# The last layer's identity part turned on VectorE and through DRAM in place of TensorE transposes

## The chip, the cores and the metric

One core of a Trainium2 chip runs the kernel. The metric is the device time of one execution in microseconds (us); the time of the kernel before is the median of 3 runs.

## The reference

`x` is 2048 x 256, `adj` 2048 x 2048, both float32. Seven products with `adj` are made, six in the first part and one (of 256 columns, so two of 128) in the second:

```python
h = jnp.maximum(_layernorm(x, axis=-1), 0.0)
x = x + _L0_gnn_ref(h, adj, W1, ..., W6)      # six times z = relu(adj @ (z @ W))
h = jnp.maximum(_layernorm(x, axis=-1), 0.0)
adj_hat = adj + jnp.eye(n)
degree = adj_hat.sum(axis=1)
d = degree ** (-0.5)
adj_norm = d[:, None] * adj_hat * d[None, :]
x = x + relu(adj_norm @ h @ W)
```

`adj_hat` is `adj` plus the identity. With `y = d * h`, the last part is `relu(d * ((adj @ y + y) @ W))`: the `+ y` is the identity part that this case is about.

## The kernel before, in words

`adj` lies in SBUF as two float16 halves, `at_hi` and `at_lo`, transposed. A product of 128 feature columns with all nodes is made of units: one unit gives 128 features x 512 nodes (`IT`) in one PSUM bank, from 16 chunks `j` of 128 nodes, three matmuls a chunk (lines 986 to 988, `products`). The 2048 nodes are four groups of 512 (`G` = 4), each of four chunks of 128 (`CG` = 4). The names in the profile are `z_hi` and `z_lo` for the halves of `z` and of the first 128 features of `y`, and `ring` for a buffer that holds many things: the halves of the last 128 features of `y` (`y1`), `pT`, `gT`, `tmp` and `yI` among them.

The order of each engine is written out by hand, and semaphores join the engines. In the last layer TensorE does, for group `it`, `unit(7)` (features 0 to 127, PSUM bank 0) and `unit(8)` (features 128 to 255, bank 1). A unit has slots: `{5: f}` runs `f` ahead of chunk 5. In group 0 both units are cut in an early part (chunks 0 to 11) and a late part (12 to 15), since the last chunks of `y` come late.

The product comes out with features on the partitions, so the identity part has to be turned from nodes x features to features x nodes. Before, this is done so:

- ScalarE, `identity(it)` (lines 456 to 461): four activations write `y32`, 128 nodes x 4 chunks x 256 features in float32 (the memory of `z_hi`, second half).
- TensorE, `y_transposed(it)` (lines 1152 to 1161): eight 128 x 128 transposes of `y32` into PSUM `work`.
- ScalarE, `identity_copy(it)` (lines 464 to 469): two activations copy `work` to `yI`, 128 features x 2 halves x 512 nodes.
- VectorE, `a_plus_i(it, h)` (line 872): `gsrc[h] = acc * sc7 + yI[:, h]`. It raises `t_ready`.
- ScalarE, `g_high(it, h)` (line 474), then VectorE, `g_low(h)` (line 818): the two float16 halves of `gsrc[h]`, raising `g_hi` and `g_split`.
- TensorE, `last_product(it, h)` (lines 1033 to 1035): twelve matmuls with `W`.
- ScalarE `result_relu` (line 482), VectorE `result` (line 881), and SyncE (SP) stores the group (line 268).

On TensorE every group but the first begins with a wait for half `h` = 0 of the group before, since its `unit(7)` overwrites bank 0:

```python
for it in range(1, G):
    pe.wait_ge(t_ready, 4 * 5 + 2 * it - 1)
    if it == 1:
        unit(7, bank(0), IT, {2: lambda: last_product(0, 0), 5: lambda: last_product(0, 1),
                              10: lambda: y_transposed(1)})
    else:
        unit(7, bank(0), it * IT, {6: lambda: last_product(it - 1, 1), 10: lambda: y_transposed(it)})
    unit(8, bank(1), it * IT, {7: lambda: next_first_product(it)})
```

`next_first_product(it)` is `last_product(it, 0)` behind a wait for `result_relu`.

Of the kernel before, what the change touches and what calls it, by code (L numbers as in the profile page):

```python
# [23 lines left out]
P = 128  # L24
F32 = mybir.dt.float32
# [4 lines left out]
ACT = mybir.ActivationFunctionType  # L30
# [12 lines left out]
def adjacency_net(nc, x, adj, adj_t, w1, w2, w3, w4, w5, w6, w7, out):  # L43
    N, D = x.shape
    NC = N // P
    H = w1.shape[1]
    Q = w3.shape[1]
    IT = 512
    G = N // IT
    CG = IT // P  # L50
# [6 lines left out]
    with ExitStack() as ctx:  # L57
# [3 lines left out]
        def sem(name):  # L61
            return ctx.enter_context(nc.semaphore(name))
# [6 lines left out]
        z_lo = sb("z_lo", [P, 2, NC, P], F16)  # L69
# [4 lines left out]
        eye = sb("eye", [P, P], F32)  # L74
# [53 lines left out]
        def flat(t, i, dt):  # L128
            return t[:, i, :, :].rearrange("p c f -> p (c f)").bitcast(dt)
# [15 lines left out]
        tmp = ring[:, 1, IT:IT + CG * D].rearrange("p (c f) -> p c f", c=CG)  # L145
        y32 = flat(z_hi, 1, F32).rearrange("p (c f) -> p c f", c=CG)
        yI = ring[:, 0, CG * D:CG * D + 2 * IT].rearrange("p (h n) -> p h n", h=2)
        y1 = ring[:, 2, :].bitcast(F16).rearrange("p (s c f) -> p s c f", s=2, c=NC)

        def abs_of(c):  # L150
# [8 lines left out]
        work = ctx.enter_context(nc.psum_tensor("work", [P, G, IT], F32))  # L159
# [42 lines left out]
        t_ready = sem("t_ready")  # L202
# [13 lines left out]
        x_relu = sem("x_relu")  # L216
        x1_done = sem("x1_done")
        yI_done = sem("yI_done")
        yt_mm = sem("yt_mm")
        yI_copied = sem("yI_copied")  # L220
        gw_mm = sem("gw_mm")
        o_relu = sem("o_relu")
        o_done = sem("o_done")
# [6 lines left out]
        @block.sync  # L230
        def _(sp):
            def load_x(p):
                a, b = (0, pieces[1][1]) if p == 0 else pieces[p + 1]
                sp.dma_start(xs[:, a:b, :], x_v[:, a:b, :]).then_inc(x_in[p], 16)

            def load_columns(c):
                sp.dma_start(ring[:, c % CG, :], adj_t[c * P:(c + 1) * P, :]).then_inc(row_in[c % CG], 16)

            load_x(0)
            sp.dma_start(W1, w1.rearrange("(h p) n -> p h n", p=P)).then_inc(w_first, 16)  # L240
            sp.dma_start(ring[:, 0, 0:N // 2], adj_t[0:P, 0:N // 2]).then_inc(left_in, 16)
            sp.dma_start(ring[:, 0, N // 2:N], adj_t[0:P, N // 2:N]).then_inc(row_in[0], 16)
            load_x(1)
            load_columns(1)
            load_x(2)
            load_columns(2)
            for dst, src in ((W2, w2), (W3, w3), (W5, w5), (W4[0:Q, :], w4), (W4[Q:P, :], w4)):
                sp.dma_start(dst, src).then_inc(w_in, 16)
            load_columns(3)
            load_x(3)  # L250
            load_x(4)
            sp.dma_start(w6s[:, :], w6).then_inc(w_late, 16)
            for c in range(CG, NC):
                sp.wait_ge(l1_mm, c - CG + 1)
                sp.wait_ge(a_lo, c - CG + 1)
                load_columns(c)
            sp.wait_ge(tab_mm, G)
            sp.dma_start(w7s[:, :, :], w7.rearrange("(h p) n -> p h n", p=P)).then_inc(w_late, 16)
            sp.wait_ge(acc_done, G)
            sp.wait_ge(a_lo, NC)  # L260
            for b in range(NC):
                if b >= 2:
                    sp.wait_ge(deg_row, b - 1)
                sp.dma_start(again[b % 2], adj[b * P:(b + 1) * P, :]).then_inc(again_in[b % 2], 16)
            stores = [CG * g for g in range(G)] + [NC - 2, NC - 1, NC]
            for c, d in zip(stores, stores[1:]):
                sp.wait_ge(o_done, d)
                sp.dma_start(out_v[:, c:d, :], xs[:, c:d, :]).then_inc(stored, 16)
            sp.wait_ge(stored, 16 * (len(stores) - 1))
# [67 lines left out]
        def _(act):  # L337
# [118 lines left out]
            def identity(it):  # L456

                if it > 0:
                    act.wait_ge(yt_mm, it)
                for c in range(CG):  # L460
                    last = normed(y32[:, c:c + 1, :], it * CG + c, rstd_i, nbias_i)
                last.then_inc(yI_done, 1)

            def identity_copy(it):

                act.wait_ge(yt_mm, it + 1)
                for h in range(2):
                    last = nc.scalar.activation(yI[:, h, :], work[:, h, :], ACT.Copy)
                last.then_inc(yI_copied, 1)

            def g_high(it, h):

                act.wait_ge(t_ready, 4 * 5 + 2 * it + h + 1)
                nc.scalar.activation(gT[:, h, 0, :], gsrc[h], ACT.Copy).then_inc(g_hi, 1)
# [9 lines left out]

            act.wait_ge(x1_done, G)
            identity(0)
            identity_copy(0)
            act.wait_ge(z_split, 4 * 6)
            g_high(0, 0)
            for it in range(1, G):  # L490
                g_high(it - 1, 1)
                identity(it)
                result_relu(it - 1)
                identity_copy(it)
                g_high(it, 0)
            result_relu(G - 1)

# [2 lines left out]
        def _(dve):  # L500
# [315 lines left out]
            def g_low(h):  # L816

                nc.vector.tensor_tensor(gT[:, h, 1, :], gsrc[h], gT[:, h, 0, :], ALU.subtract).then_inc(g_split, 1)
# [47 lines left out]
            def a_plus_i(it, h, parts=1):  # L866

                dve.wait_ge(acc_done, it * 2 + (4 * 6 + h + 1))
                dve.wait_ge(yI_copied, it + 1)
                for q in range(parts):  # L870
                    at = slice(q * IT // parts, (q + 1) * IT // parts)
                    nc.vector.scalar_tensor_tensor(out=gsrc[h][:, at], in0=acc[:, h * IT + at.start:h * IT + at.stop],
                                                   scalar=sc7[:, 0:1], in1=yI[:, h, at], op0=ALU.mult,
                                                   op1=ALU.add).then_inc(t_ready, 1)

            def result(it):

                for c in range(CG):
                    dve.wait_ge(o_relu, it * CG + (c + 1))
                    k = bass.ds(it * CG + c, 1)  # L880
                    nc.vector.tensor_tensor(xs[:, k, :], xs[:, k, :], tmp[:, c:c + 1, :], ALU.add).then_inc(o_done, 1)

            with dve.Fori(0, G - 1) as it:
                for h in range(2):
                    a_plus_i(it, h)
                    dve.wait_ge(g_hi, it * 2 + (4 + h + 1))
                    g_low(h)
                result(it)
            a_plus_i(G - 1, 0)
            dve.wait_ge(g_hi, 4 + 2 * G - 1)  # L890
# [6 lines left out]
        def _(pe):  # L897
# [92 lines left out]
            def unit(l, out_, i, slots={}, z_count=None, js=range(NC)):  # L990

                for j in js:
                    if z_count and j % CG == 0:
                        pe.wait_ge(z_split, z_count + j // CG)
                    if j in slots:
                        slots[j]()  # L1000
                    done = products(l, out_, j, i, first=j == 0, last=j == NC - 1)
                if js[-1] == NC - 1:
                    done.then_inc(acc_done, 1)
# [15 lines left out]
            def bank(it):  # L1019
                return acc[:, bass.ds(it * IT, IT)]  # L1020
# [128 lines left out]
                pe.wait_ge(x_relu, it - 1)  # L1149
                unit(6, bank(it), it * IT, slots(6, it - 1, 6))  # L1150

            def y_transposed(it):

                pe.wait_ge(yI_done, it + 1)
                if it > 0:
                    pe.wait_ge(yI_copied, it)
                for h in range(2):
                    for c in range(CG):
                        last = nc.tensor.transpose(work[:, h, c * P:(c + 1) * P], y32[:, c, h * P:(h + 1) * P],  # L1159
                                                   eye[:, :])  # L1160
                last.then_inc(yt_mm, 1)

            def last_product(it, h):

                pe.wait_ge(g_split, it * 2 + (4 + 1 + h))
                for c in range(CG):
                    done = halves_product(last4[c], h, c, w7_halves[:, :, h], start=h == 0, stop=h == 1)
                    if h == 1:
                        done.then_inc(gw_mm, 1)
# [18 lines left out]
            unit(7, bank(0), 0, {5: last_small}, z_count=4 * 5 + 1, js=early)  # L1188
            unit(8, bank(1), 0, js=early)
            pe.wait_ge(x_relu, G)  # L1190
            y_transposed(0)
            pe.wait_ge(z_split, 4 * 6)
            unit(7, bank(0), 0, js=late)
            unit(8, bank(1), 0, js=late)
            for it in range(1, G):
                pe.wait_ge(t_ready, 4 * 5 + 2 * it - 1)
                if it == 1:
                    unit(7, bank(0), IT, {2: lambda: last_product(0, 0), 5: lambda: last_product(0, 1),
                                          10: lambda: y_transposed(1)})
                else:  # L1200
                    unit(7, bank(0), it * IT, {6: lambda: last_product(it - 1, 1), 10: lambda: y_transposed(it)})
                unit(8, bank(1), it * IT, {7: lambda: next_first_product(it)})
            very_last_product()

# [20 lines left out]
```

## Time and profile before

| what | us |
|---|---|
| median of 3 runs (380.18 to 381.0) | 380.19 |
| the profiled execution, its own time | 379.74 |
| its span in the trace | 377.9 |
| TensorE (PE) busy | 370.0 (98%) |
| VectorE (DVE) busy | 152.1 (40%) |
| ScalarE (ACT) busy | 150.2 (40%) |
| GpSimd (POOL) busy | 44.9 (12%) |

### The profile page before, as it was taken

How to read it: one execution, taken by the hardware profiler on the slowest of the kernel's cores; microseconds unless marked ns; L12 is line 12 of the kernel's file. 1: busy time of each engine (PE TensorE's matmuls, PEld its weight loads, DVE VectorE, ACT ScalarE, POOL GpSimd, SP SyncE). 2: the span in 40 equal slices, each digit the busy share in tenths (PEclk: the TensorE clock that was granted, in tenths of full speed). 3: DMA queues.
4: the chain of work that ended last, by engine and by line, in shares of the span. 5: the costliest groups of instructions: out<-in, count | busy, mean ns of one | idle time of the engine just before them, and what ended most of it. 6: DMA issues, size and time to landing. Idle time of an engine off the chain costs nothing.

```text
span 377.9 us, 5004 instructions
## 1 busy us (share of the span) xinstructions
PE 370.0 (98%) x1858; PEld 188.4 (50%) x1860; DVE 152.1 (40%) x335; ACT 150.2 (40%) x185; POOL 44.9 (12%) x100
## 2 busy tenths in 40 slices
PE   7999999999999999999999999999999999999995
PEld 6554545365555445444454444544555555555552
DVE  2688998698111132321151541055653311311112
ACT  2899899960443253433320000123134420411401
POOL 2435755200000000000003001011101000000000
PEclk9999999999999999999999999999999999999999
DMA  7996676415345565334000000000000010010101
GB/s 227 385 322 232 232 254 232 173 29 222 110 150 186 222 232 215 114 125 188 18 2 0 0 0 2 0 0 2 1 0 0 3 55 2 0 55 2 55 2 56
DMA packets 10323, 38.77 MB, mean 103 GB/s; under 512 B 960, under 2 KB 6080, under 8 KB 6336
## 3 DMA queue, kind: packets, MB, share of 16 engines
q1 hardware_dynamic: 10304, 38.51, 28.4%
q8 instruction: 13, 0.21, 0.2%
q14 instruction: 6, 0.05, 0.0%
HBM read 36.41 MB, written 2.10 MB: 102 GB/s over the span
## 4 chain that ended last, share of the span: by engine, by line
PE 77%; ACT 8%; DVE 4%; DMA 4%; issue 4%; POOL 3%; SPq 1%; DVEq 0%; ACTq 0%
PE acc L986 18%; PE acc L988 18%; PE acc L987 18%; PE acc L1012 6%; DMA ring<-in_adj_t 4%; PE acc L1015 3%; ACT at_hi L359 3%; PE acc L1026 3%; ACT at_lo L352 3%; PE acc L934 1%; DVE at_lo L584 1%; PE acc L1063 1%; PE work L1046 1%; PE work L1159 1%; POOL colz L300 1%
## 5 line engine op out<-in xcount | busy, mean ns | idle before, releaser
L986 PE MATMUL acc<-at_lo,z_hi 128*128 128x512 f16 (+1 forms) x256 | 97.0, 379 | 0.0
L987 PE MATMUL acc<-at_hi,z_lo 128*128 128x512 f16 (+1 forms) x256 | 97.0, 379 | 0.0
L988 PE MATMUL acc<-at_hi,z_hi 128*128 128x512 f16 (+1 forms) x256 | 97.0, 379 | 0.0
L584 DVE SCALAR_TENSOR_TENSOR at_lo<-ring,ascale,at_hi 128x2048 f16<-128x2048 f32 x16 | 37.5, 2347 | 7.2 <-ACT at_hi L359 7.0
L988 PEld LDWEIGHTS acc<-at_hi,z_hi 128*128 128x128 f16 x256 | 25.0, 98 | 30.2
L986 PEld LDWEIGHTS acc<-at_lo,z_hi 128*128 128x128 f16 x256 | 25.2, 98 | 28.1 <-issue 0.7
L987 PEld LDWEIGHTS acc<-at_hi,z_lo 128*128 128x128 f16 x256 | 25.0, 98 | 27.9 <-issue 0.3
L359 ACT ACTIVATE at_hi<-ring,ascale 128x2048 f16<-128x2048 f32 x16 | 31.8, 1992 | 2.2 <-POOL ascale L304 2.2
L1012 PE MATMUL acc<-at_hi,z_hi 128*128 128x512 f16 x128 | 30.8, 380 | 0.0
L409 ACT ACTIVATE ring<-ring 128x2048 f32<-128x2048 f32 x16 | 30.4, 1901 | 0.2 <-DMA ring<-in_adj 0.2
L934 PE MATMUL acc<-ring,z_lo 128*128 128x512 f32 x64 | 29.4, 597 | 0.8 <-DMA ring<-in_adj_t 0.6
L934 PE MATMUL acc<-ring,z_hi 128*128 128x512 f32 x64 | 29.1, 599 | 0.2 <-DMA ring<-in_adj_t 0.2
L352 ACT ACTIVATE at_lo<-ring 128x2048 bf16<-128x2048 f32 x14 | 26.6, 1902 | 4.3 <-DMA ring<-in_adj_t 4.2
L402 ACT ACTIVATE z_hi<-acc,mm 128x512 f16<-128x512 f32 (+1 forms) x12 | 7.4, 616 | 43.3 <-PE acc L1026 36.1
L615 DVE SCALAR_TENSOR_TENSOR zT<-acc,tabrow 128x512 f32<-128x512 f32 (+1 forms) x12 | 8.3, 689 | 40.5 <-PE acc L988 40.0
L986 PE MATMUL acc<-at_lo,ring 128*128 128x512 f16 x64 | 24.3, 379 | 0.0
L987 PE MATMUL acc<-at_hi,ring 128*128 128x512 f16 x64 | 24.3, 379 | 0.0
L988 PE MATMUL acc<-at_hi,ring 128*128 128x512 f16 x64 | 24.3, 379 | 0.0
L1012 PEld LDWEIGHTS acc<-at_hi,z_hi 128*128 128x128 f16 x128 | 12.0, 100 | 15.6 <-issue 4.6
L934 PEld LDWEIGHTS acc<-ring,z_lo 128*128 128x128 f32 x64 | 11.6, 190 | 13.4 <-issue 11.3
L934 PEld LDWEIGHTS acc<-ring,z_hi 128*128 128x128 f32 x64 | 11.5, 190 | 13.1 <-issue 11.9
L402 ACT ACTIVATE z_hi<-work,mm 128x512 f32 x4 | 2.8, 688 | 35.4 <-PE work L1051 35.4
(192 smaller groups left out, 404.0 us busy)
## 6 DMA issues: line engine op xcount, KB each, us to landing
ring<-in_adj SPq DMA_DIRECT2D x16, 1024.0 KB, 4.8
ring<-in_adj_t SPq DMA_DIRECT2D x15, 1024.0 KB, 4.8
xs<-in_x SPq DMA_DIRECT2D x3, 512.0 KB, 10.7
out<-xs SPq DMA_DIRECT2D x3, 512.0 KB, 2.9
ring<-in_adj_t SPq DMA_DIRECT2D x2, 512.0 KB, 6.6
xs<-in_x SPq DMA_DIRECT2D x2, 256.0 KB, 5.2
w7s<-in_L_gnn_W SPq DMA_DIRECT2D x1, 256.0 KB, 3.1
out<-xs SPq DMA_DIRECT2D x1, 256.0 KB, 2.1
```

The lines of the kernel that those rows point to most:

```text
L352: nc.scalar.activation(abs_of(c), ring[:, c % CG, :], ACT.Abs, accum_out=rowsum[:, c:c + 1]).then_inc(abs_done, 1)
L359: nc.scalar.activation(at_hi[:, c, :], ring[:, c % CG, :], ACT.Copy, scale=ascale[:, c:c + 1]).then_inc(a_hi, 1)
L402: nc.scalar.activation(z_hi[:, l % 2, bass.ds(it * CG, CG), 0:width], z_bank(l, it, width), ACT.Copy, scale=mm[:, l + 1:l + 2]).then_inc(z ...
L409: nc.scalar.activation(again[b % 2], again[b % 2], ACT.Copy, accum_out=degree[:, b:b + 1]).then_inc(deg_row, 1)
L584: nc.vector.scalar_tensor_tensor(out=at_lo[:, c, :], in0=ring[:, c % CG, :], scalar=ascale[:, c:c + 1], in1=at_hi[:, c, :], op0=ALU.mult, ...
L934: return nc.tensor.matmul(acc[:, it * IT:(it + 1) * IT], z1_of(c), ring[:, c % CG, it * IT:(it + 1) * IT], start=c == 0, stop=c == NC - 1)
L986: nc.tensor.matmul(out_, zh, b, start=first, stop=False)
L987: nc.tensor.matmul(out_, zl, a, start=False, stop=False)
L988: return nc.tensor.matmul(out_, zh, a, start=False, stop=last)
L1012: nc.tensor.matmul(out_, z_hi[:, (l - 1) % 2, j, :], at_hi[:, j, i], start=j == 0, stop=False)
L1015: done = nc.tensor.matmul(out_[half, :], z_hi[:, (l - 1) % 2, j, 0:Q], at_lo[:, j, i], start=False, stop=j >= NC - 2)
L1026: last = nc.tensor.matmul(acc[:, bass.ds(it * IT + c * width, width)], zT[:, c * P:(c + 1) * P], w, start=True, stop=True)
```

## The change

The eight transposes of each group go. VectorE turns the 32 x 32 blocks of `y32` in place of them (`turned_blocks`: one instruction a group over 128 x 1024 float32), which puts every block's features on 32 partitions but leaves the blocks where they were. SyncE then sends the result out to a DRAM tensor `y_rows` with four DMAs (one for each 32 partitions; 128 rows of 1 KB in each), waits for them, and reads it back with eight DMAs, one for each 32 partitions and each half of `yI`: 32 partitions x 16 runs of 32 floats, which is 512 runs of 128 bytes in a DMA. `identity_copy` goes too. `identity(it + 1)` now stands ahead of `g_high(it, 1)` on ScalarE, and VectorE's loop over the groups is written out.

```diff
+        y_turned = flat(z_lo, 1, F32).rearrange("p (c f) -> p c f", c=CG)
+        y_rows = nc.dram_tensor("y_rows", (G, 32, NC, 2, CG, 32), F32, kind="Internal").ap()
...
+            def blocks_out(it):
+
+                sp.wait_ge(y_blocks, it + 1)
+                for a in range(CG):
+                    sp.dma_start(y_rows[it, :, a:NC:CG, :, :, :].rearrange("j c h b i -> j c (h b i)"),
+                                 y_turned[a * 32:a * 32 + 32, :, :]).then_inc(y_out, 16)
+
+            def rows_in(it):
+
+                sp.wait_ge(y_out, 16 * CG * (it + 1))
+                if it > 0:
+                    sp.wait_ge(t_ready, 4 * 5 + 2 * it)
+                for b in range(CG):
+                    for h in range(2):
+                        sp.dma_start(yI[b * 32:b * 32 + 32, h, :].rearrange("j (c i) -> j c i", i=32),
+                                     y_rows[it, :, :, h, b, :]).then_inc(yI_in, 16)
+
+            blocks_out(0)
+            rows_in(0)
+            for k, (c, d) in enumerate(zip(stores, stores[1:])):
+                if k + 1 < G:
+                    blocks_out(k + 1)
+                    rows_in(k + 1)
                 sp.wait_ge(o_done, d)
                 sp.dma_start(out_v[:, c:d, :], xs[:, c:d, :]).then_inc(stored, 16)
...
             def identity(it):
 
                 if it > 0:
-                    act.wait_ge(yt_mm, it)
+                    act.wait_ge(y_blocks, it)
...
             act.wait_ge(x1_done, G)
             identity(0)
-            identity_copy(0)
             act.wait_ge(z_split, 4 * 6)
             g_high(0, 0)
             for it in range(1, G):
+                identity(it)
                 g_high(it - 1, 1)
-                identity(it)
                 result_relu(it - 1)
-                identity_copy(it)
                 g_high(it, 0)
             result_relu(G - 1)
...
             def a_plus_i(it, h, parts=1):
 
                 dve.wait_ge(acc_done, it * 2 + (4 * 6 + h + 1))
-                dve.wait_ge(yI_copied, it + 1)
+                dve.wait_ge(yI_in, 16 * 2 * CG * (it + 1))
...
+            def turned_blocks(it):
+
+                dve.wait_ge(yI_done, it + 1)
+                if it > 0:
+                    dve.wait_ge(y_out, 16 * CG * it)
+                nc.vector.transpose(y_turned, y32).then_inc(y_blocks, 1)
...
-            with dve.Fori(0, G - 1) as it:
+            turned_blocks(0)
+            for it in range(G - 1):
                 for h in range(2):
                     a_plus_i(it, h)
                     dve.wait_ge(g_hi, it * 2 + (4 + h + 1))
                     g_low(h)
+                    if h == 0:
+                        turned_blocks(it + 1)
                 result(it)
...
             pe.wait_ge(x_relu, G)
-            y_transposed(0)
             pe.wait_ge(z_split, 4 * 6)
             unit(7, bank(0), 0, js=late)
             unit(8, bank(1), 0, js=late)
             for it in range(1, G):
                 pe.wait_ge(t_ready, 4 * 5 + 2 * it - 1)
                 if it == 1:
-                    unit(7, bank(0), IT, {2: lambda: last_product(0, 0), 5: lambda: last_product(0, 1),
-                                          10: lambda: y_transposed(1)})
+                    unit(7, bank(0), IT, {2: lambda: last_product(0, 0), 5: lambda: last_product(0, 1)})
                 else:
-                    unit(7, bank(0), it * IT, {6: lambda: last_product(it - 1, 1), 10: lambda: y_transposed(it)})
+                    unit(7, bank(0), it * IT, {6: lambda: last_product(it - 1, 1)})
```

How VectorE's order changes at the start of the last layer. L872 and L889 are `a_plus_i`, L818 and L835 `g_low`, L855 and L872 of the second piece the end of `split_y`. Before:

```order
L855 TENSOR_TENSOR ring<-ring 128x512
L883 UNCONDITIONAL_BRANCH
L883 ISA
L869 REGISTER_ALU [waits acc_done]
L872 SCALAR_TENSOR_TENSOR ring<-acc,sc,ring 128x512 [waits yI_copied]
L886 REGISTER_ALU
L818 TENSOR_TENSOR ring<-ring 128x512 [waits g_hi]
L868 REGISTER_ALU
L872 SCALAR_TENSOR_TENSOR zT<-acc,sc,ring 128x512 [waits yI_copied,acc_done]
```

In the changed kernel:

```order
L872 TENSOR_TENSOR ring<-ring 128x512
L898 STREAM_TRANSPOSE z_lo<-z_hi 128x1024 [waits yI_done]
L889 SCALAR_TENSOR_TENSOR ring<-acc,sc,ring 128x512 [waits yI_in,acc_done]
L835 TENSOR_TENSOR ring<-ring 128x512 [waits g_hi]
L898 STREAM_TRANSPOSE z_lo<-z_hi 128x1024 [waits y_out,yI_done]
L889 SCALAR_TENSOR_TENSOR zT<-acc,sc,ring 128x512 [waits yI_in,acc_done]
```

A transpose of blocks now stands ahead of the first `a_plus_i`, and the one of the next group between the two halves of group 0.

SyncE's order at the same place, in the changed kernel (before, the first store followed the loads of `adj` directly). L274 is `blocks_out`, L284 `rows_in`, L294 the store of results:

```order
L274 DMA y_rows<-z_lo 128x1x256 [waits y_blocks]
L274 DMA y_rows<-z_lo 128x1x256 x3
L284 DMA ring<-y_rows 32x16x32 [waits y_out]
L284 DMA ring<-y_rows 32x16x32 x7
L274 DMA y_rows<-z_lo 128x1x256 [waits y_blocks]
L274 DMA y_rows<-z_lo 128x1x256 x3
L284 DMA ring<-y_rows 32x16x32 [waits t_ready,y_out]
L284 DMA ring<-y_rows 32x16x32 x7
L294 DMA out<-xs 128x4x256 [waits o_done]
```

Two trips of four and eight DMAs now stand ahead of the first store, and two more pairs ahead of the second and third.

## Rows read from the trace of the kernel before

**Rows 1.** Windows: us, busy us (and count) of PE, PEld, DVE, ACT, POOL; PEclk; DMA share; GB/s.
```profile
300.00:372.00 72.00, 71.94 (x384) 37.64 (x381) 11.96 (x24) 16.46 (x34) 0.00 (x0) 1.00 0.07 23
```
**Rows 2.** The chain that ended last, first and last transposes: start us, us, what.
```profile
291.94 0.87 PE work L1159 x8
...
355.51 0.87 PE work L1159 x8
```
**Rows 3.** Timeline of PE, group 1's unit(7): start us, us, engine, line, operation.
```profile
297.83 0.38 PE L986 MATMUL acc<-at_lo,z_hi 128*128 128x512 f16 x1
...
299.12 0.27 PE L1033 MATMUL acc<-ring 128*128 128x256 f16 x1
...
302.38 0.27 PE L1033 MATMUL acc<-ring 128*128 128x256 f16 x1
```
**Rows 4.** Timeline of ACT and DVE, 287 to 298 us, [idle before <-releaser].
```profile
287.86 2.06 ACT L443 ACTIVATE z_hi<-xs,nbias_i,rstd_i 128x256 f32<-128x256 f32 x4
289.39 0.68 DVE L855 TENSOR_TENSOR ring<-ring 128x512 f16<-128x512 f32 x1
295.54 0.75 DVE L872 SCALAR_TENSOR_TENSOR ring<-acc,sc,ring 128x512 f32<-128x512 f32 x1 [5.47 <-PE acc L988]
296.39 0.63 ACT L474 ACTIVATE ring<-ring 128x512 f16<-128x512 f32 x1 [2.46 <-DVE ring L872]
297.05 0.69 DVE L818 TENSOR_TENSOR ring<-ring 128x512 f16<-128x512 f32 x1 [0.76 <-ACT ring L474]
```
**Rows 5.** Timeline of DVE, two instructions near to a block transpose in size.
```profile
280.82 1.22 DVE L831 TENSOR_TENSOR xs<-xs,ring 128x1024 f32<-128x1024 f32 x1 [1.19 <-ACT ring L449]
...
288.32 0.42 DVE L853 CAST ring<-ring 128x512 f16<-128x512 f32 x1
```
**Rows 6.** Timeline of SP's queue at the start, two issues in a row.
```profile
1.21 0.46 SPq L240 DMA_DIRECT2D wts<-in_L_gnn_W  x1
1.72 0.46 SPq L241 DMA_DIRECT2D ring<-in_adj_t  x1
```
**Rows 7.** DMA issues: count, KB each, median us from issue to landing.
```profile
out<-xs SPq DMA_DIRECT2D x3, 512.0 KB, 2.9
...
out<-xs SPq DMA_DIRECT2D x2, 128.0 KB, 2.0
```
**Rows 8.** DMA packets and queue (packets, MB, share of 16 engines), window 304.5 to 309.
```profile
DMA packets 528, 0.52 MB, mean 117 GB/s; under 512 B 16, under 2 KB 528, under 8 KB 528
...
q1 hardware_dynamic: 528, 0.52, 34.1%
```
**Rows 9.** The same, window 3 to 3.5.
```profile
DMA packets 248, 0.13 MB, mean 256 GB/s; under 512 B 22, under 2 KB 246, under 8 KB 248
...
q1 hardware_dynamic: 248, 0.13, 84.4%
```
**Rows 10.** Timelines of PE and DVE, groups 1 and 2.
```profile
311.68 0.38 PE L986 MATMUL acc<-at_lo,ring 128*128 128x512 f16 x1
...
316.21 0.27 PE L1033 MATMUL acc<-ring 128*128 128x256 f16 x1
...
323.35 0.38 PE L986 MATMUL acc<-at_lo,z_hi 128*128 128x512 f16 x1
323.55 0.75 DVE L872 SCALAR_TENSOR_TENSOR zT<-acc,sc,ring 128x512 f32<-128x512 f32 x1 [9.44 <-PE acc L988]
...
340.43 0.27 PE L1033 MATMUL acc<-ring 128*128 128x256 f16 x1
```
**Rows 11.** Timeline of PE at the start and after its last matmuls.
```profile
2.34 1.06 PE L901 MATMUL work<-ones 128*128 128x128 f32 x4
...
5.72 0.61 PE L901 MATMUL work<-ones 128*128 128x128 f32 x4
...
373.49 1.03 PE L1176 MATMUL work<-w7s,zT 128*128 128x256 f32 x4
```
**Rows 12.** Windows, the last 0.4 us: columns as in rows 1.
```profile
377.50:377.90 0.40, 0.00 (x0) 0.00 (x0) 0.00 (x0) 0.00 (x0) 0.00 (x0) 0.50 0.00 0
```

More of the change, by code:

```diff
@@ L218, in adjacency_net @@
         yI_done = sem("yI_done")
-        yt_mm = sem("yt_mm")
-        yI_copied = sem("yI_copied")
+        y_blocks = sem("y_blocks")
+        y_out = sem("y_out")
+        yI_in = sem("yI_in")
         gw_mm = sem("gw_mm")
@@ L265, in _ @@
             stores = [CG * g for g in range(G)] + [NC - 2, NC - 1, NC]
-            for c, d in zip(stores, stores[1:]):
+            def blocks_out(it):
[17 more added lines that the diff above has]
+                    rows_in(k + 1)
                 sp.wait_ge(o_done, d)
@@ L462, in identity @@
                 last.then_inc(yI_done, 1)
[L464 to L469, printed above, removed]
             def g_high(it, h):
@@ L1150, in _ @@
                 unit(6, bank(it), it * IT, slots(6, it - 1, 6))
[L1152 to L1161, printed above, removed]
             def last_product(it, h):
```

## The prediction

> **What bounds the kernel now.** I read the windows first: in the last layer TensorE is busy in 71.94 of 72 us, at a granted clock of 1.00 [rows 1]. Then the chain of work that ended last: from the middle of the kernel to 372 us it runs through TensorE alone, and the four groups of eight transposes stand on it with 0.87 us each [rows 2]. So whatever leaves TensorE is gained in full, and whatever makes TensorE wait is lost in full. VectorE and ScalarE have time to spare, and the DMA queue is nearly empty there. The question is then not how much work the new path has, but when its result is due. Last I read the timelines around the due point: group 1's unit(7) starts at 297.83 [rows 3], and it may not start before VectorE's first a_plus_i, which begins at 295.54 and takes 0.75 us [rows 4]. That a_plus_i needs yI, and the data for yI, y32, is only complete at 287.86 + 2.06 = 289.92 [rows 4].
>
> **What is removed.** Four times 0.87 us of TensorE, 3.5 us, all on the chain. The first 0.87 comes before the due point, the other three (2.6 us) behind it. ScalarE's eight copies go too; they lay beside TensorE's work and give nothing.
>
> **What is added, and when yI(0) lands.** VectorE is free at 289.39 + 0.68 = 290.07 [rows 4], so the block transpose begins at about 290.1. No row shows one. Nearest by size and type is the add over 128x1024 float32 with 1.22 us; the conversion of 128x512 with 0.42 us would make 0.84 for twice the size, and twice the add is 2.44 [rows 5]. I take 1.2 us: blocks done at 291.3.
>
> SyncE issues four DMAs. Two issues follow each other by 0.5 us [rows 6], so the fourth starts at 292.85; a DMA of 128 KB lands 2.0 us after issue [rows 7]: out at 294.85, seen by SyncE at 294.9.
>
> Then eight DMAs of 64 KB in 512 runs of 128 B. Their time L has three parts. A fixed part: the store of 512 KB lands in 2.9 us [rows 7], and its 512 packets of 1 KB took 0.341 x 4.5 us x 16 engines / 528 = 46.5 ns each [rows 8], so 32 an engine are 1.5 us, and 1.4 is left. The packets: 8 x 512 / 16 = 256 for each of 16 engines. No row has 128 B packets. Where packets averaged 525 B (0.13 MB in 248), one took 0.844 x 0.5 x 16 / 248 = 27.2 ns [rows 9]. The lower end is a price by bytes, an eighth of 46.5 = 5.8 ns; the upper end is the whole 46.5 ns. I take the row nearest in size, 27.2 ns: 7.0 us, L = 1.4 + 7.0 = 8.4. By the upper end L is 1.4 + 11.9 = 13.3. By the lower end the issues limit it: seven times 0.5, then 1.4 and 0.2, L = 5.1.
>
> So T, the landing of yI(0), is 294.9 + 8.4 = 303.3 (300.0 to 308.2). With its first transposes gone, TensorE stands at 297.83 - 0.87 = 296.96 and waits there.
>
> The Trainium skill, "DMA: Bandwidth & Descriptors", section Specifications, puts the smallest transfer at full rate at 512 B and says that below it the DMA engine reads, modifies and writes. If that doubled the 27.2 ns, L would be 15.3 and T 310.2; no row here has packets that would decide it, since nearly all under 512 B are the ones that raise semaphores. The next parts don't need it.
>
> **From T to the second slot.** a_plus_i(0, 0) begins at T + 0.05 and ends at T + 0.8; TensorE starts unit(7) at T + 0.85, after 7.2 us without work. Two chains meet at slot 5, last_product(0, 1), which stood at 302.38 [rows 3]:
> - TensorE's own: from the unit's start to slot 5 it needs 302.38 - 297.83 = 4.55 us. But its clock will have fallen: 377.5 to 377.9 us shows a granted clock of 0.50 (1.2 of 2.4 GHz), with the last matmuls ended at 373.49 + 1.03 = 374.52 [rows 11, 12]. At the start the same small matmuls came some 0.43 us apart at 2.34 and 0.11 apart at 5.72 [rows 11], so a slow stretch of about 3.2 us is my estimate here too; at half speed that is 1.6 us lost. Slot 5 at T + 7.0.
> - The data's: a_plus_i (to T + 0.8), g_high 0.63, then ScalarE's identity(1), 2.06, because VectorE's turned_blocks(1) stands ahead of a_plus_i(0, 1) and waits for it (to T + 3.5), the block transpose 1.2, a_plus_i 0.75, g_high 0.63, g_low 0.69 all but the transpose from [rows 4], with 0.03 to 0.1 at each handover: T + 6.9.
>
> They come out alike, so slot 5 is at T + 7.0 = 310.3, which is 7.9 later than 302.38. That holds the loss of all of group 0 and the gain of the first transposes.
>
> **Later groups.** y32 of group 1 is turned by T + 4.7; four DMAs out by T + 8.3, eight in by T + 8.3 + L. TensorE passes slot 5 at T + 7.0 and starts unit(8) 311.68 - 0.87 - 302.38 = 8.4 later, and its slot 7 (last_product(1, 0)) comes 316.21 - 311.68 = 4.5 after that [rows 3, 10], at T + 20. yI must be there 2.2 us sooner (0.75 + 0.63 + 0.69 and handovers), at T + 17.8. The slack is 9.5 - L: 1.1 us at L = 8.4. For groups 2 and 3 the read waits for a_plus_i(it - 1, 1), which ends at 323.55 + 0.75 = 324.30, 0.95 after unit(7) starts at 323.35; slot 7 of unit(8) comes 340.43 - 323.35 - 0.87 = 16.2 after that start [rows 10], less 2.2: slack 13.0 - L. Both are covered at 8.4, and the cover is TensorE's own work; if a read takes over 9.5 us, group 1 waits as well. From group 1 on the block transpose is free, as VectorE idles 9.44 us before a_plus_i(1, 1) [rows 10]. The stores are queued on SyncE behind two more trips, but the last three come after every trip and nothing else waits for one. No transfer of others competes: rows 1 has the DMAs at 0.07.
>
> **Sum.** + 7.9 (slot 5) - 2.6 (three groups of transposes) = + 5.3 us. On the profiled execution's 379.74 that is 385.0; the median is 0.45 higher, so 385.5. A difference under 0.3% (1.1 us) can hardly be told from none in this kernel.
>
> **Rivals.**
> 1. *The small packets are dear.* At 46.5 ns T is 308.2: slot 5 + 12.8, group 1 waits 3.8 more, groups 2 and 3 0.3 each, less 2.6: + 14.6, 394.8. For it: the 525 B packets cost more than half of the 1 KB ones, so the price falls slower than the bytes may suggest. Against: it did fall. Beyond it lies the doubled price of the page named above: slot 5 + 14.8, group 1 waits 5.8, groups 2 and 3 2.3 each, less 2.6: + 22.6, 402.8.
> 2. *The small packets are nearly free.* L = 5.1, T = 300.0: TensorE waits 3.9 us, slot 5 + 4.6, less 2.6: + 2.0, 382.2. For it: 46.5 to 27.2 ns from 1 KB to 525 B is nearly by bytes. Against: a run of 128 B asks DRAM anew each time.
> 3. *Both trips fit, and the kernel gets faster.* The place is TensorE's wait at the start of unit(7) of group 1. By the data's chain the total is T + 6.9 - 302.38 - 2.6, which is zero at T = 298.1 and - 1.1 at 297.0. With T under 295 all 3.5 us would stay: 376.7. For it: the engines are idle otherwise. Against: 291.3 to 297.0 is 5.7 us for two trips, of which the two landings alone take over 3.4 and twelve issues 5 more at 0.5; the issues would have to come about 0.15 us apart.
> 4. *The change does not take the transposes off TensorE's order*, or they were hidden: excluded by the chain in rows 2 and by the order.
>
> **How the numbers follow.** Forecast 0.60 (385.5), rival 1 0.20 (of it the doubled price 0.06), rival 2 0.15, rival 3 0.05 (of it 0.02 over 1.1 us faster, 0.03 within). A block transpose of 2.44 us would add 1.2 twice, if not hidden: 387.9, inside the forecast's own case; one of 0.84 would take off 0.7. The range goes from 382.0, which takes in rival 2's time, to 395.5, which takes in rival 1's first time; left out are rival 3, the doubled price and some of both edges. Faster by over 0.3%: 0.02; within: 0.03; slower: 0.95.
>
> **What would show it.** In the changed kernel's trace: a gap on TensorE of about 7 us that starts near 297.0, released by VectorE's a_plus_i, itself released by the read; block transposes of about 1.2 us, the first ending near 291.3; the first read issued at 294.9 and the last landed at 303.3; packets of about 27 ns; half clock after the gap; last_product(0, 1) at 310.3; no gap at slot 7 in groups 1 to 3. Wrong would be a gap at slot 7 (L over 9.5), no gap at all at 297, or transfers whose cost lies in their issue and not in their packets.

## The result and the profile after

The changed kernel takes 386.09 us (median of 5 runs, 385.4 to 387.72) against 380.19 before: a ratio of 1.0157, 95% interval 1.0132 to 1.0182. The profiled execution took 386.80 us, 7.06 more than the one before, where the medians differ by 5.9; its span is 385.0. TensorE is busy for 369.1 us (370.0 before), so the time came as waiting, not as work.

The waits of the changed kernel between 290 and 330 us. Each line says who waited for whom, the us in total, how often, and the longest wait. L889 is VectorE's `a_plus_i`, L1013 the first matmul of a chunk (`products`). T is the moment at which VectorE has group 0's `yI`, and slot 5 is `last_product(0, 1)` in group 1's `unit(7)`, as in the prediction.

```profile
DVE ring L889 <- DMA ring<-y_rows: 19.6, 2, 13.2
PEld acc L1013 <- DVE ring L889: 8.7, 1, 8.7
PE acc L1013 <- DVE ring L889: 8.2, 1, 8.2
```

TensorE waited once, 8.2 us, for VectorE's a_plus_i, and that one for the read back. VectorE's second wait for a read was covered by TensorE's own work. The chain of work that ended last shows the trip in order (start us, us, what). L898 is the block transpose, L274 the four DMAs out, L284 the eight back:

```profile
289.94 1.17 DVE z_lo L898
...
291.13 0.65 SPq L274
...
293.11 3.74 DMA y_rows<-z_lo
...
296.87 0.59 SPq L284
...
301.52 2.73 DMA ring<-y_rows
...
304.35 0.76 DVE ring L889
...
305.16 0.61 PE acc L1013
```

The first seven issues of the reads, 296.87 to 301.52, stand on the chain one after the other; only behind the eighth is there a transfer. So the way back is bound by the issues and one landing, not by the packets. The packets of the eight reads, window 298 to 304.4:

```profile
DMA packets 4224, 0.52 MB, mean 82 GB/s; under 512 B 4224, under 2 KB 4224, under 8 KB 4224
...
q1 hardware_dynamic: 4224, 0.52, 52.5%
```

One took 0.525 x 6.4 us x 16 / 4224 = 12.7 ns of a DMA engine. The clock around the gap, by windows (columns as in rows 1):

```profile
300.00:305.00 5.00, 0.00 (x0) 0.00 (x0) 0.65 (x1) 0.00 (x0) 0.00 (x0) 0.50 0.44 69
305.00:309.80 4.80, 4.64 (x16) 2.40 (x17) 2.67 (x4) 2.66 (x6) 0.00 (x0) 0.50 0.01 2
310.00:312.00 2.00, 2.00 (x12) 0.97 (x10) 0.69 (x1) 0.36 (x1) 0.00 (x0) 1.00 0.73 171
```

The granted clock is at 0.50 (1.2 GHz) before TensorE's work begins again and stays there until about 309.8. The timeline of TensorE gives both ends of its way to slot 5:

```profile
305.16 0.61 PE L1013 MATMUL acc<-at_lo,z_hi 128*128 128x512 f16 x1 [8.18 <-DVE ring L889]
...
312.04 0.27 PE L1060 MATMUL acc<-ring 128*128 128x256 f16 x1
```

That is 6.88 us where 4.55 were needed before [rows 3]. From slot 5 on, TensorE never waits again up to the very last product. Slot 5 stands 312.04 - 302.38 = 9.66 us later than before, three groups of transposes give 2.6 back, and 7.06 is the difference of the two profiled executions.

### The profile page after: what moved, and what is told of

It reads as the page before. It is cut to its first block, busy times and chain, and to the rows that moved or that the text cites. A ratio compares the mean times of both kernels' runs of the same rounds, so it can differ in the third digit from the quotient of the medians.

```text
span 385.0 us, 4944 instructions
## 1 busy us (share of the span) xinstructions
PE 369.1 (96%) x1826; PEld 186.0 (48%) x1828; DVE 156.8 (41%) x339; ACT 145.9 (38%) x177; POOL 45.1 (12%) x100
## 4 chain that ended last, share of the span: by engine, by line
PE 70%; ACT 8%; DVE 6%; DMA 5%; issue 4%; POOL 3%; SPq 2%; DVEq 0%; POOLq 0%; ACTq 0%
PE acc L1013 17%; PE acc L1015 17%; PE acc L1014 17%; PE acc L1039 6%; DMA ring<-in_adj_t 4%; PE acc L1042 3%; PE acc L1053 3%; ACT at_hi L385 3%; ACT at_lo L378 3%; PE acc L961 1%; DVE at_lo L601 1%; PE acc L1090 1%; SPq L284 1%; PE work L1073 1%; DMA y_rows<-z_lo 1%
## 5 line engine op out<-in xcount | busy, mean ns | idle before, releaser
L1013 PE MATMUL acc<-at_lo,z_hi 128*128 128x512 f16 (+1 forms) x256 | 97.5, 381 | 8.2 <-DVE ring L889 8.2
L1013 PEld LDWEIGHTS acc<-at_lo,z_hi 128*128 128x128 f16 x256 | 25.3, 99 | 37.3 <-DVE ring L889 8.7
L1013 PE MATMUL acc<-at_lo,ring 128*128 128x512 f16 x64 | 24.3, 379 | 0.0
L493 ACT ACTIVATE ring<-ring 128x512 f16<-128x512 f32 x4 | 2.5, 629 | 36.2 <-DVE ring L889 36.2
```

What stands on the lines that cost most here:

```text
L1013: nc.tensor.matmul(out_, zh, b, start=first, stop=False)
```

## The experiments

The theory was that the whole loss is one wait of TensorE, for group 0's trip, with the half clock behind it, and that the rest of the change is a gain. Rivals were that the new path is dear in itself (DMAs, block transposes, later groups) and that the packets limit the trip. Diffs are against the changed kernel.

**The change for groups 1 to 3 alone** (cut diff; the semaphore counts follow):

```diff
-            blocks_out(0)
-            rows_in(0)
...
             identity(0)
+            identity_copy(0)
...
-            turned_blocks(0)
...
             pe.wait_ge(x_relu, G)
+            y_transposed(0)
```

> The change for groups 1 to 3 alone; group 0 is turned by TensorE as before. Theory (the loss is one wait of TensorE for group 0's trip through DRAM, and the trips of the later groups are covered): no gap at 297 us, clock 1.00 all through, three groups of transposes saved, 3 x 0.87 = 2.6 us, less up to 0.3 us because a block transpose still stands between the two halves of group 0: 377.6 to 377.9 us, ratio 0.993 to 0.994. Rival (the DMAs, the block transposes or the later trips also slow the kernel): at or above the 380.2 us of before, with gaps on TensorE in groups 1 to 3.

Measured 377.41 us against 379.97 for the kernel before on the same chip, ratio 0.9932 (0.9915 to 0.9948): 2.6 us faster than before, 0.2 us under the range expected. From 286 to 372 us TensorE has only this wait:

```profile
PE acc L1213 <- DVE zT L902: 0.6, 1, 0.6
```

It is the one ahead of the very last product, which the kernel before has too. So the later trips, their 36 DMAs and the three block transposes cost nothing that can be measured, and each group of transposes taken off TensorE gives its 0.87 us.

**Group 0's trip made during layer 6.** Its identity goes to the memory of `tabrow`, its turned blocks to the place of `yI`:

```diff
+                if it == 1:
+                    for c in range(CG):
+                        last = normed(y32_first[:, c:c + 1, :], c, rstd_i, nbias_i)
+                    last.then_inc(yI_done, 1)
                 act.wait_ge(ln_ready, it + 1)
...
-            identity(0)
...
                 x1_stats(it)
+                if it == 1:
+                    dve.wait_ge(yI_done, 1)
+                    nc.vector.transpose(first_turned, y32_first).then_inc(y_blocks, 1)
...
-            turned_blocks(0)
```

> All four groups by the new path, but group 0's identity, block transpose and trip are made during layer 6, some 25 us earlier. Theory: yI(0) has landed long before it is due, so all four groups of transposes are saved, 4 x 0.87 = 3.5 us: 376.7 us, ratio 0.991. Slot 5 of group 1's unit(7) near 301.5, where TensorE's own chain (296.96 + 4.55) and the data's (294.7 + 6.9) meet. Rival (the new path costs more than its latency): above 378 us.

Measured 376.91 us, ratio 0.9919 (0.9899 to 0.9938): faster than both kernels. SyncE's queue and TensorE's timeline in it:

```profile
264.34 2.58 SPq L276 DMA_DIRECT2D y_rows<-ring  x4
268.73 5.29 SPq L286 DMA_DIRECT2D ring<-y_rows  x8
```
```profile
297.60 0.38 PE L1020 MATMUL acc<-at_lo,z_hi 128*128 128x512 f16 x1
...
302.15 0.27 PE L1067 MATMUL acc<-ring 128*128 128x256 f16 x1
```

The same twelve DMAs are issued 27 us sooner, and unit(7) reaches slot 5 in the old 4.55 us. Windows of this run:

```profile
292.00:303.00 11.00, 11.00 (x62) 5.95 (x61) 4.01 (x5) 3.54 (x7) 0.00 (x0) 1.00 0.15 35
303.00:369.00 66.00, 66.00 (x339) 32.87 (x337) 14.27 (x24) 11.47 (x25) 0.00 (x0) 1.00 0.30 67
```

TensorE has no idle time and full clock. The gain is 3.1 us where 3.5 were expected, and 3.5 lies within the interval. Beyond its latency, the path has no cost that can be measured here.

**TensorE kept busy in the gap**, by matmuls into a free PSUM bank which nobody reads:

```diff
+            for _ in range(36):
+                nc.tensor.matmul(work[:, 0, :], z_hi[:, 0, 0, :], at_hi[:, 0, 0:IT], start=True, stop=True)
             for it in range(1, G):
                 pe.wait_ge(t_ready, 4 * 5 + 2 * it - 1)
```

> The change, with 36 matmuls that nobody reads (7.8 us) put on TensorE where it waited 8.2 us. Theory: granted clock 1.00 after the gap, so TensorE's own chain to slot 5 is 4.55 us again and not 6.9; but then the data's chain binds (last g_low of group 0 ended at 311.08 in the changed kernel), so slot 5 moves only from 312.04 to 311.1: 0.9 us gained, 385.2 us. Rival A (the clock is the whole of it): slot 5 at 309.7, 2.3 us gained. Rival B (the clock after the gap costs nothing): no gain, slot 5 at 312.0.

Measured 385.75 us, ratio 1.0162 (1.0143 to 1.0182), which can't be told from the change. In the profile the clock stayed at 1.00, unit(7) began at 304.47, and TensorE then waited at slot 5 for VectorE's g_low (L835):

```profile
310.44 0.28 PE L1060 MATMUL acc<-ring 128*128 128x256 f16 x1 [1.11 <-DVE ring L835]
```

So the data's chain took over, as the theory said. The 0.9 us that were expected did not come; the change's repeat below shows why.

**Busy, and the block transpose of group 1 behind group 0's second half:**

```diff
-                    if h == 0:
+                    if h == (1 if it == 0 else 0):
                         turned_blocks(it + 1)
```

> As the run before, and the block transpose of group 1 moved on VectorE behind group 0's second half. Theory: the data's chain gets 3.3 us shorter, TensorE's own chain at full clock binds: slot 5 at 305.16 + 4.55 = 309.7, 2.3 us gained over the change, 383.8 us; group 1's trip starts 1.2 us later, which its slack of about 2 us holds. Rival (the order on VectorE is off the path): the same as the run before.

Measured 386.34 us, ratio 1.0173 (1.0156 to 1.019): my expectation missed. Slot 5 did come 4.55 us after unit(7)'s start (304.83 to 309.38), but TensorE waited at slot 7 of unit(8) in group 1:

```profile
323.72 0.27 PE L1060 MATMUL acc<-ring 128*128 128x256 f16 x1 [1.22 <-DVE ring L835]
```

In the change group 1's yI landed near 320.9 and was due at 312.04 + 12.95 - 2.2 = 322.8, 1.9 us of slack. Here the trip began 1.1 us later after T, which the expectation had counted as 1.2, and TensorE came 2.3 us sooner, which it had not: the slack is eaten from both sides.

**The reorder alone:**

> The change with only the block transpose of group 1 moved behind group 0's second half on VectorE. Theory: TensorE's own chain at half clock binds slot 5 (312.04), and the data's chain ended 1 us before it, so a shorter data chain gains nothing: 386.1 us, slot 5 unchanged from T + 7.75. Rival (the block transpose between the halves is what holds slot 5): 1 to 3 us gained.

Measured 387.06 us, ratio 1.0178 (1.0161 to 1.0195): no gain, as expected, and against the rival. But slot 5 came only 6.0 us after the start (305.31 to 311.35), where the change had 6.88. The data's chain can't have held it, since g_low had ended at 309.18; this is TensorE's own way, begun at half clock.

**Two queues for group 0's DMAs** (cut; the loops of SyncE start at 2 for group 0):

```diff
+            act.wait_ge(y_blocks, 1)
+            for a in range(2):
+                nc.scalar.dma_start(y_rows[0, :, a:NC:CG, :, :, :].rearrange("j c h b i -> j c (h b i)"),
+                                    y_turned[a * 32:a * 32 + 32, :, :]).then_inc(y_out, 16)
+            act.wait_ge(y_out, 16 * CG)
+            for b in range(2):
+                for h in range(2):
+                    nc.scalar.dma_start(yI[b * 32:b * 32 + 32, h, :].rearrange("j (c i) -> j c i", i=32),
+                                        y_rows[0, :, :, h, b, :]).then_inc(yI_in, 16)
```

> The change with half of group 0's DMAs (two of four out, four of eight back) issued from ScalarE's queue, which idles there. Theory (issues limit the trip: 0.67 us from one to the next): out saves 2 x 0.67 = 1.3 us, back from 7.4 to about 5.9 us (then the packets, 3.4 us of 16 engines, take over): T earlier by about 2.8 us, from 304.3 to 301.5, time 383.3 us. Rival (packets or DRAM limit the trip): T within 0.5 us of 304.3 and time 386.

Measured 384.98 us, ratio 1.0123 (1.0107 to 1.014), between the 383.3 of the theory and the 386 of the rival; the profiled execution was the fastest of the five, 383.32. SyncE's queue and VectorE:

```profile
296.22 2.60 SPq L284 DMA_DIRECT2D ring<-y_rows  x4
```
```profile
301.75 0.75 DVE L898 SCALAR_TENSOR_TENSOR ring<-acc,sc,ring 128x512 f32<-128x512 f32 x1 [10.84 <-DMA ring<-y_rows]
```

The way back fell from 7.4 to 5.5 us, so the issues did limit it. The way out did not fall: 290.9 to 296.2, 5.3 us, where a trip during layer 6 or group 1's takes 4.3 to 4.4. Nearest to a cause for this 1 us is a fetch of 16 KB of instructions on another DMA queue. It stands in this window in the kernel before too, and in every trace here in which group 0's trip does; group 1's way out at 309.10, with no such fetch beside it, took 4.3. In the changed kernel, window 293 to 293.5:

```profile
q8 instruction: 1, 0.02, 19.8%
```

That is 0.198 x 0.5 us x 16 = 1.58 us of one DMA engine, beside 5.74 us for the way out from the first issue (291.13 to 296.87). By the same reading the kept-busy run has 1.07 and 5.30, the busy and reordered 0.95 and 5.17, the reordered 0.95 and 5.10, the long runs below 1.34 and 5.55, the repeat of the change 1.06 and 5.26. The difference is 4.15 to 4.23 us each time, so the way out grows with the fetch. No run took the fetch away: that it is the cause is argued from this agreement and not shown.

**Long runs in the reads** (yI then holds the identity part in a wrong order):

```diff
-                        sp.dma_start(yI[b * 32:b * 32 + 32, h, :].rearrange("j (c i) -> j c i", i=32),
-                                     y_rows[it, :, :, h, b, :]).then_inc(yI_in, 16)
+                        k = (2 * b + h) * IT
+                        sp.dma_start(yI[b * 32:b * 32 + 32, h, :],
+                                     y_rows[it].rearrange("j c h b i -> j (c h b i)")[:, k:k + IT]).then_inc(yI_in, 16)
```

> The eight reads take 32 x 2 KB runs in place of 512 x 128 B, the same bytes; yI then holds the identity part in a wrong order. Theory (an issue costs its 0.63 us because of the instruction, not of the runs): reads still issued 0.67 us apart, L still 7.0 to 7.4 us, DMA share far lower. Rival A (issue cost grows with the runs): issues about 0.4 us, L about 5.0 us. Rival B (packets limit it): L about 5 us with issues unchanged.

One execution: 384.7 us. SyncE's queue and VectorE:

```profile
297.46 3.60 SPq L285 DMA_DIRECT2D ring<-y_rows  x8
```
```profile
302.80 0.75 DVE L890 SCALAR_TENSOR_TENSOR ring<-acc,sc,ring 128x512 f32<-128x512 f32 x1 [10.92 <-DMA ring<-y_rows]
```

The theory missed and rival A came true: eight issues in 3.60 us in place of 5.28, 0.45 apart and not 0.67, and L = 5.3. The issue of a DMA of 32 rows held the queue 0.42 us, one of 128 rows of 1 KB some 0.60, of 512 runs 0.63, of 1024 runs 0.68 (medians of the issues here, in the change and in the next run). Whether the number of pieces or their pattern sets this is not settled.

**The scatter moved to the writes:** four writes of 1024 runs of 128 B, four reads of 32 rows of 4 KB.

```diff
-        y_turned = flat(z_lo, 1, F32).rearrange("p (c f) -> p c f", c=CG)
+        y_turned = flat(z_lo, 1, F32).rearrange("p (b h c i) -> p c h b i", c=CG, h=2, b=CG)
+        turned_rows = flat(z_lo, 1, F32)
...
+                    sp.dma_start(y_rows[it, :, :, a, :],
+                                 turned_rows[a * 32:a * 32 + 32, :].rearrange("j (r i) -> j r i", i=32)).then_inc(y_out, 16)
...
+                    sp.dma_start(ring[b * 32:b * 32 + 32, 0, CG * D:2 * CG * D],
+                                 y_rows[it].rearrange("j (b r) a i -> j b (r a i)", b=CG)[:, b, :]).then_inc(yI_in, 16)
```

> The 128 B runs are moved to the write side: four writes of 1024 runs of 128 B, then four reads of 32 rows of 4 KB, so eight DMAs a group and not twelve. Theory: four issues fewer on the trip, 4 x 0.67 = 2.7 us, less what the 1024 runs a write add in packets (64 an engine x 13 ns = 0.9 us): T near 302.5, 384.3 us. Rival (short writes to DRAM cost far more than short reads): T at or above 304.3.

Measured 384.93 us, ratio 1.0127 (1.0102 to 1.0153), and T at 301.2. SyncE's queue:

```profile
290.98 3.53 SPq L275 DMA_DIRECT2D y_rows<-z_lo  x4
297.06 1.74 SPq L284 DMA_DIRECT2D ring<-y_rows  x4
```

The way back is 4.1 us, the way out 6.1. A packet of 128 B cost no more written (0.624 x 5 us x 16 / 4160 = 12.0 ns, window 292 to 297) than read (12.7). The reads of this version give the price of the short ones: the same 0.52 MB in rows of 4 KB, window 297 to 302:

```profile
q1 hardware_dynamic: 192, 0.52, 33.9%
```

That is 0.339 x 5 us x 16 = 27.1 us of DMA engines, where the 128 B runs of the change took 0.525 x 6.4 x 16 = 53.8: twice as much for the same bytes.

**The scatter version with TensorE busy (22 matmuls) and the reorder, and two yardsticks on the same chip:**

> The scatter-on-write version with 22 unread matmuls in TensorE's gap and group 1's block transpose behind group 0's second half. In the profile of the scatter version slot 5 came 6.61 us after unit(7) began at half clock, and group 1's yI landed well before it was due. Theory (clock and order were worth 2 us, and in the fourth run group 1's trip ate what they gave): slot 5 is 4.55 us after the start, no gap in group 1, 2.1 us gained over the scatter version: 382.9 us. Rival (half clock after the gap costs nothing in the end): the scatter version's 384.9.

> The change itself once more, beside the run before it on the same chip, as the measure for the small differences: 386 us, ratio 1.0157 within 0.002.

> The scatter-on-write version once more on the same chip, so that the first of these runs has its own yardstick: 384.9 us, between the change and the first run.

Measured 382.38 us (ratio 1.0065, 1.0048 to 1.0082), 387.01 (1.0187, 1.0165 to 1.0208) and 385.04 (1.013, 1.0108 to 1.0152). The repeat of the change came out 0.003 above the ratio expected, beyond the 0.002 allowed, though the two intervals overlap: differences of a microsecond between runs on different chips prove little. With a shorter trip group 1 has slack again, and clock and order together give 2.7 us by the medians, 2.1 expected. TensorE's start and slot 5, first of this version, then of the scatter version:

```profile
302.40 0.39 PE L1013 MATMUL acc<-at_lo,z_hi 128*128 128x512 f16 x1 [0.71 <-DVE ring L889]
...
307.11 0.27 PE L1060 MATMUL acc<-ring 128*128 128x256 f16 x1
```
```profile
303.59 0.61 PE L1013 MATMUL acc<-at_lo,z_hi 128*128 128x512 f16 x1 [5.43 <-DVE ring L889]
...
309.98 0.27 PE L1060 MATMUL acc<-ring 128*128 128x256 f16 x1
```

4.71 us against 6.39. To compare profiles whose earlier stages differ by up to 1.4 us, I count from the start of group 0's block transpose to slot 5:

| run | block transpose starts | slot 5 | between |
|---|---|---|---|
| the change | 289.86 | 312.04 | 22.2 |
| the change again | 290.62 | 311.26 | 20.6 |
| kept busy | 289.73 | 310.44 | 20.7 |
| busy and reordered | 290.10 | 309.38, then 1.4 at slot 7 | 19.3 + 1.4 |
| reordered | 290.72 | 311.35 | 20.6 |
| two queues | 289.67 | 308.57 | 18.9 |
| scatter on write | 289.71 | 308.62 | 18.9 |
| scatter, again | 291.04 | 309.98 | 18.9 |
| scatter, busy, reordered | 289.82 | 307.11 | 17.3 |

By this count clock and order together give 1.6 us (18.9 to 17.3); the rest of the 2.7 has no cause that was found. The three runs without a shorter trip all end where the change's repeat does, and the repeat shows why. Its last g_low of group 0:

```profile
310.51 0.69 DVE L835 TENSOR_TENSOR ring<-zT,ring 128x512 f16<-128x512 f32 x1 [0.70 <-ACT ring L493]
```

It ended at 311.20, and slot 5 came at 311.26, so there TensorE's own chain (6.0 us in the reordered run, where nothing else held it) and the data's end together, and group 1's yI had 0.9 us to spare (g_low done at 323.31, due at 324.23). Removing one or two of the three uncovers the next. The first profile of the change has 1.6 us more than the repeat: 0.5 in the way out (5.74 against 5.26), 0.2 in the way back, and 0.9 in the slow stretch (6.88 us to slot 5; 5.99 in the repeat, 305.27 to 311.26). One issue of its way out took 1.97 us in place of 0.6, and its fetch took 0.5 us longer; which of the two made the 0.5 us is open.

## Why the prediction held, and which of its steps missed

The forecast was 385.5 us, the measured median 386.09. The place and the kind of the loss are the ones forecast: one wait at the start of group 1's unit(7), released by the read, with half clock behind it, and no wait in a later group. What sets the read's time is not: one of the prediction's own signs of being wrong, "transfers whose cost lies in their issue and not in their packets", came. That the number is so near is in part luck. In the profile slot 5 stands 1.7 us later than the 310.3 forecast (block transpose - 0.2, way out + 2.2, way back - 1.0, clock + 0.7), and the profiled execution took 386.80 where 385.0 was forecast; but the forecast put the median 0.45 above the profile, and it fell 0.7 below.

- *Transposes off TensorE, 0.87 us a group:* right, shown by the first two runs (2.6 us for three groups, 3.1 for four).
- *Block transpose 1.2 us:* 1.24, and the blocks were done at 291.1 (291.3 forecast).
- *The way out, 3.6 us:* too short by 2.2 us in the first profile (291.1 to 296.87) and by 1.7 in the repeat. Both rows were too cheap for this DMA: issues come 0.66 us apart and not 0.5 [rows 6], and one lands after 2.4 us in the median and not 2.0 [rows 7]. The larger part is that the last of group 0 took 3.7, where the instruction fetch stands beside it.
- *The way back, L = 8.4 us:* measured 7.4, but the step failed in its reason. The prediction took 27.2 ns a packet from [rows 9] and so let the packets set L; they took 12.7, or 3.4 us in all. The eight issues set L: 7 x 0.67 + 2.7. Rival 2 (L = 5.1) had this mechanism, with an issue of 0.5 and a landing of 1.6. Its packets at 5.8 ns were too cheap by half. Rival 1, packets at 46.5 ns, is excluded, and so are the 54.4 ns behind the 402.8. The Trainium skill, "DMA: Bandwidth & Descriptors", section Specifications, puts transfers under 512 B below full rate. The traces agree, with twice the engine time of 4 KB rows for the same bytes (53.8 against 27.1 us), but here that lay off the path.
- *T = 303.3:* 304.3. The way out and the way back together were forecast at 12.0 us and took 13.2; the way back's miss hides half of the way out's.
- *Half clock for about 3.2 us, 1.6 us lost:* it fell as forecast. TensorE worked at half clock for 4.8 us in the first profile (305.16 to about 309.9) and lost 2.3; in the repeat 2.8 us and 1.4. One reading behind it was off: the matmuls at 2.34 stand 0.21 us apart (four in 1.06, each 0.42 long), not 0.43. That is twice the 0.11 at 5.72, as half clock asks.
- *The data's chain to slot 5, T + 6.9:* g_low ended at 311.08, T + 6.8. Right, and seen to bind once the clock was kept.
- *Rival 3's twelve issues about 0.15 us apart:* a slip. The 5.7 us less 3.4 for the landings leave 2.3 for ten steps between issues, 0.23 each; measured, they are 0.67 apart, so the rival is out either way.
- *Later groups covered, slack 9.5 - L:* right; group 1's read took 7.5 us and no gap came. The slack is thin: 1.9 us in the first profile, 0.9 in the repeat, and gone in the fourth run.

## What to carry to other kernels

A path that takes work off the bounding engine is worth its full length only if its latency ends before the due point: look for the first use, where there was no time to start early, apart from the steady state. Here one of four groups turned a gain of 3.1 us into a loss of 5.9, and starting that group's trip 27 us sooner, in memory that was idle, gave the gain. This chain of small DMAs was priced by its issues and landings and not by its packets; whether yours is, the chain of work in the trace tells. When several chains end within a microsecond, a run that removes one of them says nothing of what it costs.

## What I had not expected of the hardware

- A packet of 128 B between SBUF and DRAM took 12 to 13 ns of a DMA engine, against 46.5 for 1 KB [rows 8]; read in such runs, 0.52 MB kept the engines busy twice as long as in rows of 4 KB.
- SyncE's issue took 0.42 us for DMAs of 32 long rows and 0.60 to 0.68 for those of 128 to 1024 shorter pieces (medians), and single issues took up to 1.97 us.
- One fetch of 16 KB of instructions, 0.95 to 1.58 us on one DMA engine, went with a way out that was longer by about its own time in six profiles.
- Two queues brought the same eight reads home in 5.5 us in place of 7.4; from one queue they had kept the DMA engines 52.5% busy.
- After a wait of 5 to 8 us, TensorE's way to slot 5 varied between 5.99 and 6.88 us over seven profiles (4.55 at full clock), without relation to the length of the wait: the granted clock came back at another point of the way each time, 2.8 us after the start in the repeat, 4.8 in the first profile.
